# A block list built from ranks and one product, the context issued ahead of its mask row, and ten filler products at the first norm

## The edit

The list is built by ranks: a product with the strictly upper triangle counts the listed blocks ahead of each block, a second one keeps the block's number; one VectorE instruction writes each number at its rank in a row of `place`, and a product with ones adds the rows up. The list is in rising instead of falling order. The casts of three constants move behind the list. For each block the context's index is read and its transfer issued before the mask row's. In the loop VectorE takes the mask row after the key copies of its block. TensorE issues ten products of 256 columns into an unused bank before it waits for the first norm. Some semaphores are merged.

```diff
+        ranked = sb("ranked", [NBLK, 2])
+        place = sb("place", [NBLK, NLIST])
+        iota = sb("iota", [NBLK, NLIST])
...
                     c = sp.value_load(ctx_ix[0:1, bass.ds(i * 2 + b, 1)], min_val=0, max_val=NBLK - 1)
+                    sp.dma_start(ctx_t[b], ctx_v[bass.ds(c, 1)].rearrange("b p j d -> (b p) j d")).then_inc(ctx_in[b], 16)
                     m = sp.value_load(mask_ix[0:1, bass.ds(i * 2 + b, 1)], min_val=0, max_val=NBLK)
                     sp.dma_start(mask_row[0:1, b, :], mask_rows_v[bass.ds(m, 1), :]).then_inc(mrow_in[b], 16)
-                    sp.dma_start(ctx_t[b], ctx_v[bass.ds(c, 1)].rearrange("b p j d -> (b p) j d")).then_inc(ctx_in[b], 16)
...
-            link(nc.vector.memset(work[:, :], -1.0))
...
-            nc.vector.tensor_copy(identb[:, :], ident).then_inc(constb_set, 1)
-            nc.vector.tensor_copy(upperb[:, :], cst[:, C_UP:C_UP + P]).then_inc(constb_set, 1)
-            nc.vector.tensor_copy(causalb[:, :], cst[:, C_CAUS:C_CAUS + P]).then_inc(constb_set, 1)
+            nc.vector.tensor_copy(iota[:, 0:CAP], cst[0:NBLK, C_I40:C_I40 + CAP])
+            link(nc.vector.tensor_scalar(iota[:, CAP:NLIST], cst[0:NBLK, C_I40:C_I40 + NLIST - CAP], float(CAP), None, ALU.add))
             dve.wait_ge(any_ps, 1)
             nc.vector.tensor_scalar(valid[:, :], ps[:, 6, 64:65], 1.0, None, ALU.min)
-            link(nc.vector.tensor_copy(work[:, 0:NBLK], ps[0:1, 6, 0:NBLK]))
-            for r in range(NLIST // 8):
-                src, dst = (work, work2) if r % 2 == 0 else (work2, work)
-                link(nc.vector.max(order[:, 8 * r:8 * r + 8], src[:, :]))
-                link(nc.vector.match_replace(dst[:, :], order[:, 8 * r:8 * r + 8], src[:, :], -1.0))
+            link(nc.vector.tensor_copy(ranked[:, :], ps[0:NBLK, 6, 0:2]))
+            nc.vector.tensor_scalar(place[:, :], iota[:, :], ranked[:, 0:1], ranked[:, 1:2], ALU.is_equal, ALU.mult)\
+                .then_inc(place_ready, 1)
+            dve.wait_ge(list_ps, 1)
+            order = ps[0:1, 5, 0:NLIST]
...
             nc.vector.tensor_scalar(pairs_i[:, :], pairs_f[:, :], 1.0, None, ALU.max).then_inc(list_ready, 1)
 
+            nc.vector.tensor_copy(identb[:, :], ident).then_inc(constb_set, 1)
+            nc.vector.tensor_copy(upperb[:, :], cst[:, C_UP:C_UP + P]).then_inc(constb_set, 1)
+            nc.vector.tensor_copy(causalb[:, :], cst[:, C_CAUS:C_CAUS + P]).then_inc(constb_set, 1)
...
                 for b in range(2):
+                    for c in range(1, NC, 2):
+                        dve.wait_ge(t_filled[1], 10 * i + 4 * b + c // 2 + 1)
+                        nc.vector.tensor_copy(kT[b][:, c, :], ps[:, 5, :]).then_inc(t_drained[1], 1)
                     dve.wait_ge(mrow_in[b], 16 * i + 16)
...
-                for b in range(2):
-                    for c in range(1, NC, 2):
-                        dve.wait_ge(t_filled[1], 10 * i + 4 * b + c // 2 + 1)
-                        nc.vector.tensor_copy(kT[b][:, c, :], ps[:, 5, :]).then_inc(t_drained[1], 1)
...
-            mm(ps[0:1, 6, 0:NBLK], any_blk[:, :], cst[0:NBLK, C_BNO:C_BNO + NBLK], start=True, stop=True)
+            mm(ps[0:NBLK, 6, 0:1], cst[0:NBLK, C_UP:C_UP + NBLK], any_blk[:, :], start=True, stop=True)
+            mm(ps[0:NBLK, 6, 1:2], cst[0:NBLK, C_BNO:C_BNO + NBLK], any_blk[:, :], start=True, stop=True)
             mm(ps[:, 6, 64:65], onesf[0:NBLK, :], any_blk[:, :], start=True, stop=True).then_inc(any_ps, 1)
+            pe.wait_ge(place_ready, 1)
+            mm(ps[0:1, 5, 0:NLIST], onesf[0:NBLK, 0:1], place[:, :], start=True, stop=True).then_inc(list_ps, 1)
+            for _ in range(10):
+                mm(ps[:, 7, 0:TOK], cst[:, 0:P], cst[:, 0:TOK], start=True, stop=True)
             layernorm_turn(0)
```

More of the change, by code:

```diff
@@ L117, in build @@
         any_blk = sb("any_blk", [NBLK, 1])
-        work = sb("work", [1, NLIST])
-        work2 = sb("work2", [1, NLIST])
-        order = sb("order", [1, NLIST])
+        ranked = sb("ranked", [NBLK, 2])
+        place = sb("place", [NBLK, NLIST])
+        iota = sb("iota", [NBLK, NLIST])
         pair_on = sb("pair_on", [1, NLIST // 2])
@@ L263, in build @@
         any_ready, any_ps, list_ready = sem("any_ready"), sem("any_ps"), sem("list_ready")
+        place_ready, list_ps = sem("place_ready"), sem("list_ps")
         b1_ps, b1T_ready = sem("b1_ps"), sem("b1T_ready")
-        ln_var_ready = [sem(f"ln_var_ready{n}") for n in range(3)]
-        ln_sd_ready = [sem(f"ln_sd_ready{n}") for n in range(3)]
+        ln_var_ready, ln2_var_ready = sem("ln_var_ready"), sem("ln2_var_ready")
+        ln_sd_ready, ln2_sd_ready = sem("ln_sd_ready"), sem("ln2_sd_ready")
         ln_h_ready = [sem(f"ln_h_ready{n}") for n in range(3)]
@@ L434, in layernorm_sd @@
             def layernorm_sd(n):
-                act.wait_ge(ln_var_ready[n], 1)
-                nc.scalar.activation(ln_sd[:, :], ln_var[:, :], ACT.Sqrt).then_inc(ln_sd_ready[n], 1)
+                act.wait_ge(ln_var_ready, n + 1)
+                nc.scalar.activation(ln_sd[:, :], ln_var[:, :], ACT.Sqrt).then_inc(ln_sd_ready, 1)
             def layernorm_drain(n, scale, hT=hT):
@@ L592, in _ @@
             for t in range(NT):
-                act.wait_ge(ln_var_ready[2], t + 1)
-                nc.scalar.activation(ln_sd[:, t:t + 1], ln_var[:, t:t + 1], ACT.Sqrt).then_inc(ln_sd_ready[2], 1)
+                act.wait_ge(ln2_var_ready, t + 1)
+                nc.scalar.activation(ln_sd[:, t:t + 1], ln_var[:, t:t + 1], ACT.Sqrt).then_inc(ln2_sd_ready, 1)
             drain(0, 0)
@@ L657, in layernorm @@
                 link(last)
-                nc.vector.tensor_scalar(ln_var[:, :], ln_mv[:, :, 1], EPS, None, ALU.add).then_inc(ln_var_ready[n], 1)
-                dve.wait_ge(ln_sd_ready[n], 1)
+                nc.vector.tensor_scalar(ln_var[:, :], ln_mv[:, :, 1], EPS, None, ALU.add).then_inc(ln_var_ready, 1)
+                dve.wait_ge(ln_sd_ready, n + 1)
                 link(nc.vector.reciprocal(ln_rs[:, :], ln_sd[:, :]))
@@ L824, in tile_stats @@
                 link(nc.vector.bn_aggr(ln_mv[:, t, :], ln_st[:, t, :, :].rearrange("p a s -> p (a s)")))
-                nc.vector.tensor_scalar(ln_var[:, t:t + 1], ln_mv[:, t, 1:2], EPS, None, ALU.add).then_inc(ln_var_ready[2], 1)
+                nc.vector.tensor_scalar(ln_var[:, t:t + 1], ln_mv[:, t, 1:2], EPS, None, ALU.add).then_inc(ln2_var_ready, 1)
             def tile_normal(t):
-                dve.wait_ge(ln_sd_ready[2], t + 1)
+                dve.wait_ge(ln2_sd_ready, t + 1)
                 link(nc.vector.reciprocal(ln_rs[:, t:t + 1], ln_sd[:, t:t + 1]))
```

## What the kernel has to compute

```python
def xattn(h, ctx, mask):                  # h = layernorm(x): 256 x 1024, ctx: 25088 x 1024
    scores = einsum('bsd,bmd->bsm', h, ctx) / sqrt(1024)
    scores = where(mask[:, None, :], scores, -1e30)
    readout = einsum('bsm,bmd->bsd', softmax(scores), ctx)
    return where(any(mask, -1)[:, None, None], readout, 0)
...
mask_BxS2_bk0 = logical_not(arange(25088) < len)   # only rows at the end of the context are on
x = x + xattn(layernorm(x), ctx_2048, mask_BxS2_bk0)
x = x + attn(layernorm(x), Wqa, Wqb, Wkva, Wkvb, Wout)
x = x + ffn(layernorm(x), gate_w, w1, b1, w2, b2, wd, wu, sw1, sb1, sw2, sb2, swd, swu)
```

## Baseline

| | before |
|---|---|
| time, median of 3 runs | 1204.83 us |
| the profiled execution's own time | 1204.73 us |
| its span | 1202.9 us |
| TensorE matmul (PE) busy | 1167.9 us, 97% |
| VectorE (DVE) busy | 930.7 us, 77% |
| ScalarE (ACT) busy | 815.6 us, 68% |
| chain that ended last | PE 79%, DVE 11%, issue 4%, ACT 4%, DMA 1% |

### Its profile

One profiled execution on the slowest core, in us unless ns is written; L12 is line 12 of the kernel. 1 busy time (PEld: TensorE's weight loads), 2 busy tenths in 40 slices (PEclk: granted clock), 3 DMA queues, 4 the chain that ended last, 5 costly groups with the idle time before them and its releaser, 6 DMA issues.

```text
span 1202.9 us, 19781 instructions
## 1 busy us (share of the span) xinstructions
PE 1167.9 (97%) x7418; PEld 933.7 (78%) x7418; DVE 930.7 (77%) x955; ACT 815.6 (68%) x1009; POOL 2.2 (0%) x8
## 2 busy tenths in 40 slices
PE   4999999998999999999999999999999999999998
PEld 3447577777878888888879888978887897879876
DVE  5113344457799889978997999799889979997997
ACT  1110243335988688959877886889688868977894
POOL 0000000000000000000000000000000000000000
PEclk9999999999999999999999999999999999999999
DMA  7605100063699999999999999899999999999991
GB/s 256 258 1 209 71 1 1 1 210 94 232 359 377 332 306 365 374 311 325 362 371 285 354 372 346 303 355 378 324 310 366 373 300 332 371 361 303 358 369 72
DMA packets 239857, 332.15 MB, mean 276 GB/s; under 512 B 15755, under 2 KB 165598, under 8 KB 239056
## 3 DMA queue, kind: packets, MB, share of 16 engines
q1 hardware_dynamic: 239824, 331.70, 81.4%
HBM read 330.63 MB, written 1.05 MB: 276 GB/s over the span
## 4 chain that ended last, share of the span: by engine, by line
PE 79%; DVE 11%; issue 4%; ACT 4%; DMA 1%; DVEq 0%; SPq 0%; ACTq 0%
PE ps L1332 15%; PE ps L1320 12%; PE ps L1325 8%; PE ps L1336 8%; PE ps L1366 7%; PE ps L1347 7%; DVE w_lo L867 6%; PE ps L1232 4%; PE ps L1123 2%; PE ps L1094 2%; ACT w_hi L524 2%; PE ps L1202 1%; DVE x_sb L860 1%; PE ps L1170 1%; PE ps L1294 1%
## 5 line engine op out<-in xcount | busy, mean ns | idle before, releaser
L867 DVE TENSOR_TENSOR w_lo<-raw,w_hi 128x2048 fp32r<-128x2048 f32 x288 | 655.3, 2287 | 73.3 <-ACT w_hi L524 71.6
L524 ACT ACTIVATE w_hi<-raw 128x2048 fp32r<-128x2048 f32 x288 | 549.5, 1914 | 139.8 <-PE ps L1336 63.9
L1320 PE MATMUL ps<-xs_hl,w_hi 128*128 128x160 f32 x2048 | 322.0, 255 | 0.0
L1320 PEld LDWEIGHTS ps<-xs_hl,w_hi 128*128 128x128 f32 x2048 | 315.9, 188 | 5.2
L1325 PE MATMUL ps<-w_lo,xs_hl 128*80 128x256 f32 x1024 | 289.8, 283 | 2.5 <-DVE w_lo L867 2.5
L1325 PEld LDWEIGHTS ps<-w_lo,xs_hl 128*80 128x80 f32 x1024 | 154.7, 151 | 8.5 <-DVE w_lo L867 5.3
L1332 PE MATMUL ps<-w_hi,hid_hi 128*80 128x512 f32 x512 | 141.0, 397 | 0.0
L1336 PE MATMUL ps<-w_lo,hid_hi 128*80 128x512 f32 x512 | 138.5, 391 | 0.0
L1332 PE MATMUL ps<-w_hi,hid_lo 128*80 128x512 f32 x512 | 138.2, 391 | 0.0
L1336 PEld LDWEIGHTS ps<-w_lo,hid_hi 128*80 128x80 f32 x512 | 75.6, 148 | 41.9
L1332 PEld LDWEIGHTS ps<-w_hi,hid_lo 128*80 128x80 f32 x512 | 75.4, 148 | 42.1 <-DVE hid_lo L883 1.6
(11 more groups left out here) (250 smaller groups left out, 1296.9 us busy)
## 6 DMA issues: line engine op xcount, KB each, us to landing
raw<-in_L_ffn_w_dram SPq DMA_DIRECT2D x256, 1024.0 KB, 6.8
raw<-in_L_ffn_sw_dram SPq DMA_DIRECT2D x32, 1024.0 KB, 7.8
ring<-in_L_attn_Wout_dram SPq DMA_DIRECT2D x4, 2048.0 KB, 15.7
ring<-in_ctx_dram SPq DMA_DIRECT2D x2, 2048.0 KB, 9.3
ring<-in_L_attn_Wkvb_dram SPq DMA_DIRECT2D x1, 4096.0 KB, 24.2
ring<-in_L_attn_Wqb_dram SPq DMA_DIRECT2D x1, 3072.0 KB, 17.4
late<-in_L_ffn_wu_dram SPq DMA_DIRECT2D x24, 128.0 KB
arena<-in_L_attn_Wkva_dram SPq DMA_DIRECT2D x1, 1280.0 KB, 16.3
```

Source lines behind the costliest of these rows:

```text
L524: nc.scalar.activation(w_s[0][:, n % SPLIT, :], raw[:, n % RAW, :], ACT.Copy).then_inc(w_hi_done, 1)
L867: nc.vector.tensor_tensor(w_s[1][:, n % SPLIT, :], raw[:, n % RAW, :], w_s[0][:, n % SPLIT, :].bitcast(F32), ALU.subtract).then_inc(w_lo_d ...
L1320: last = mm(two_parts[:, x, j].rearrange("p h s -> p (h s)"), hi[:, c, j * P:(j + 1) * P], xs_hl[:, c].rearrange("p h s -> p (h s)"), star ...
```

## A guess before measuring

The start was taken as bound by block list, index loading, context transfer, then TensorE, which carries 79% of the span. Context 3.7 plus clock 1.3 made 5.0 us: 1204.8 - 5.0 = 1199.8 us, range 1197.8 to 1202.2.

## On the chip

New time over old: 1.0331, so slower.

The changed kernel takes 1245.54 us (median of four, 1241.58 to 1246.75) against 1205.11 us of the kernel before in the same comparison: ratio 1.0331, 95% interval 1.0316 to 1.0347. It was to be 5 us faster and is 40 us slower.

The account below looks back on a forecast made before the run.

Parts of the forecast that it names:

- The list: At the start on VectorE: 0.9 us in place of 3.9 us of seven max-and-replace rounds, ready 3.0 us sooner.
- The context: First context transfer at the start: issued ahead of the mask row's, it lands 3.7 us sooner, near 16.9 us.
- The fillers and the clock: TensorE ahead of the first norm: fillers of 4.5 to 9 us keep it fast, gaining 1.3 us of at most 2.2.
- The expert stage only shifts: The expert loop after the start: it moves earlier with the start and adds no term of its own to the sum.
- The other side: At the start: fillers overrun at half speed, context waits, later mask row holds up bias products; 1205.5 us, slower 0.02.

## Review

### Why the prediction was wrong

The prediction was that the start would be some 5 us shorter and that the expert stage would only shift, 1199.8 us in all. The kernel took 1245.54 us, and the kernel before 1205.11.

**The list: right.** It was to be ready 3.0 us sooner with ranks and one product in place of seven rounds of sorting. The last step of the list began at 6.69 us instead of 9.68, 2.99 us sooner.

**The context: right.** It was to be issued 4.2 us sooner and land 3.7 us sooner, with some time lost to the transfer of x. It was issued 4.14 us sooner and landed 4.07 sooner; next to nothing was lost.

**The fillers and the clock: right in kind, sized too low.** The fillers were to take 4.5 to 9 us and to give back 1.3 us, of at most 2.2. They took 6.21 us and ended as the norm's first tile came; the first transposes and score pieces then ran at the fast pace (1.98 us for pieces that took 3.07 before). By the first expert 6.1 us were gained; less the 4.07 of the context that leaves 2.0 us for the faster pace, where 1.3 were counted. With the fillers alone taken out the gain was 2.6 us in all, although list and context stayed early: TensorE, slow through the norm, took up the keys only at 18.83 us instead of 17.16, and slowly. So the fillers were worth 3.5 us, since without them TensorE and not the context sets the start. The gain is not a sure one. Two kernels with as many filler columns, cut into five products of 512 columns and fifty of 51, were slow at their first keys all the same (granted clock 0.50 from 18 to 20 us in both), and their first experts began 4.2 and 2.6 us early; why was not shown.

**"The expert stage only shifts": this step failed.** The prediction put the change of that stage at nothing and gave no reason; no line of the stage is in the diff. The main cause of the measured outcome is that 48 more TensorE instructions ahead of the expert loop move the loop's code, and that in its new place the loop is fetched anew at every return. At each of six returns TensorE stood up to 4.9 us, 28.9 us in all, waiting for nothing that the profile shows; after the stop at 414 us it had a granted clock of 0.50 for 4.5 us and a mean of 0.76 for the next 4.5. Standing and slower products together (28.9 and 17.7 us) are 46.6 us, 7.8 for a return, and 46.6 less the 6.1 gained is the 40.5 us by which the span grew. The instruction queue shows the same: 76 packets instead of 22, nine more for each return.

That it is the place of the code, and neither the fillers' work nor the earlier start, was shown from both sides. The kernel before with nothing but twelve one-column products ahead of the loop, 48 instructions and hardly any work, took 1247.83 us, with six stops and 76 packets. The changed kernel with its filler columns cut into fifty products, 160 instructions longer still, took 1201.34 us, with 23 packets and no stop. The changed kernel with the same columns in fewer products, four instructions shorter than the kernel before, took 1200.92 us, with 22 packets and no stop. Against the kernel before, then, -4 and +208 instructions are fast and +48 is slow. At +8 the executions went apart: the kernel before with two one-column products took 1203.62 to 1250.89 us, the changed kernel without its fillers 1202.27 to 1249.74. That suggests that the kernel before stood right at the edge, but the long executions were not traced, and it is not shown that they have the stops.

The trace before held a hint: one instruction packet in the 688 us from 412 to 1100, and that one behind the last return, for a body of some 780 records and as many weight loads a round (5463 records in seven rounds). By that the loop was being held whole, and nothing said by how much room.

The Trainium skill, page "Runtime: NRT & Kernel Launch", section "Instruction fetch mechanics", says that a taken branch whose target is not in the window held forces a fetch before execution goes on; the trace agrees, with stops of up to 4.9 us at the returns and two packets in the first of them. Where it speaks of a window of two pages, the kernel before differs: no packet came in its six returns. The same section has 2048 instructions for TensorE's store, refilled in blocks of 256. By that an estimate of the body (two times 780 from the trace, and some 80 waits, register steps and branches in the program, about 1640) is 6.4 blocks, so that it touches seven or eight by its place; with one more fetched beyond its end that is eight, which fit, or nine. The nine packets a return agree. That the loop's head is dropped because of the block beyond the end is argued and was not shown.

**The other side.** The prediction gave "slower" a chance of 2% and saw it only as a start that gains nothing, 1205.5 us. The path that came true was in neither its sum nor its rivals.

### What to carry to other kernels

Instructions added ahead of a long loop move the loop's code, and a loop that was held may then be fetched anew at every return, as here with 48 of them. Before a change to straight-line code, compare the loop's instruction packets with its returns: no packet over many returns means that it is held, and that its place may be worth more than the change (46.6 us here against 6.1). Look at the instruction queue's packets and at waits for "issue" at the loop's head before blaming the lines that were changed. Few wide products move the loop less than many narrow ones, but here, as fillers, neither five of 512 columns nor fifty of 51 kept the first keys fast as ten of 256 did.

### What the runs showed of the hardware that was not expected

- With eight more instructions (two one-column products) ahead of a loop one kernel's four executions lay 47 us apart (1203.62 to 1250.89 us), while 13 executions of the kernel without them lay within 2.3 us (1203.22 to 1205.51). What the long ones consist of was not shown.
- A return with a stop of up to 4.9 us cost 7.2 to 7.8 us, since TensorE came back at 1.2 GHz: the 4.5 us behind one had 0.50 and the next 4.5 us 0.76 granted.
- As many filler columns did not have the same effect in other products: after ten of 256 columns the first score pieces took 1.98 us, after five of 512 they took 2.49 and after fifty of 51 (32 output rows) 3.61, each following a pause of 1.7 to 1.9 us. The granted clock from 18 to 20 us was 1.00 in the first and 0.50 in the other two.
- In the kernel before the granted clock reads 1.00 from 14 to 24 us, and yet the sixteen transposes of the norm took 3.68 us, where they took 1.97 behind the fillers: the granted clock did not show the slow start.
